# Turning the feature rows of a feature-crossing kernel two dimensions at a time, and making its row triples by loads

### Which function is being tuned?

```python
e = jnp.stack([tbl_0[ids[:, 0]], ..., tbl_38[ids[:, 38]]], axis=1)     # B, 39, 16
x0 = e
z0 = jnp.einsum('bid,bjd->bdij', x0, x0).reshape(B, D, F0 * F0)
cur0 = relu(jnp.einsum('bdk,kl->bld', z0, W0))                         # W0: 1521 x 128
next_h, direct0 = jnp.split(cur0, 2, axis=1)                           # 64 and 64
z1 = jnp.einsum('bid,bjd->bdij', x0, next_h).reshape(B, D, F0 * 64)
cur1 = relu(jnp.einsum('bdk,kl->bld', z1, W1))                         # W1: 2496 x 128
z = jnp.sum(jnp.concatenate([direct0, cur1], axis=1), axis=-1)
h = jnp.concatenate([z, dense_ctx], axis=1)
h = relu(h @ W_top1 + b_top1); h = relu(h @ W_top2 + b_top2)
y = h @ W_top3
```

### Which lines change?

- The unit is laid out as 60 rows per dimension (39 features and the first 21 again), and one transpose turns two dimensions at once (120 rows): 4 transposes per unit instead of 8. ScalarE copies 120 x 512 out of PSUM instead of 128 x 1024. HBM holds 60 rows per unit, written in two stores with runs of 128 numbers.
- The triples (a feature and its next two) are made when they are loaded, by an access pattern in which three rows overlap. The first ring tile, which was the copied tile itself, is now loaded as well. Ring tiles have 126 rows instead of 128.
- The ids of tile 0 are loaded by themselves and first, the tables of the one-hot reads after the ids have landed, and the weights after the second of those tables.
- Tile 0 reads 16 fields by one-hot matmuls as before, tile 1 only 8, so that GpSimd gathers 23 and 31 tables instead of 23 and 23.
- The one-hot ids are laid out in 128 x 512 instead of 8 x 1024 pieces, and the innermost dimension of the masked products is the one that is summed.

```diff
-WRAP = 6
-RING = SH * 59 + 1
+RING = 60
+ROWS = 3 * (P // 3)
+PAIRS = DH // 2
-HOT_TILES = 2
-HOT = 16
+HOT_GROUPS = (4, 2)
...
+            def ring(u, first, rows):
+                x = x_rows[u, first:first + rows // SH, :]
+                return bass.AP(x.tensor, x.offset, [[C, rows // SH], [C, SH], [1, C]])
+
             def load_base(u, c):
...
-                first = SH * TURNED[c]
-                src = x_rows[u, first:first + ROWS0:SH, :].unsqueeze(1).to_broadcast([F, SH, C])
+                src = x_rows[u, TURNED[c]:TURNED[c] + F, :].unsqueeze(1).to_broadcast([F, SH, C])
                 sp.dma_start(base[c][0:ROWS0, :], src).then_inc(base_loaded[c], 16)
-                sp.dma_start(base[c][ROWS0:P, :], x_rows[u, EXTRA[c]:EXTRA[c] + P - ROWS0, :]).then_inc(base_loaded[c], 16)
+                sp.dma_start(base[c][ROWS0:ROWS, :], ring(u, EXTRA[c] // SH, ROWS - ROWS0)).then_inc(base_loaded[c], 16)
...
-                sp.dma_start(more[t], x_rows[u, 3 * SH * t:3 * SH * t + P, :]).then_inc(more_loaded[t - 1], 16)
+                sp.dma_start(more[t][0:ROWS, :], ring(u, SH * t, ROWS)).then_inc(more_loaded[t], 16)
...
             load_base(0, 0)
+            load_more(0, 0)
...
-            sp.dma_start(ids_all[:, :, :], ids.bitcast(U32)).then_inc(ids_loaded, 16)
...
+            sp.dma_start(ids_all[:, 0:1, :], ids[:, 0:1, :].bitcast(U32)).then_inc(ids_loaded, 16)
+            sp.dma_start(hot_row[0], hot_ids[0].bitcast(U32)).then_inc(hot_ids_loaded[0], 16)
             sp.dma_start(hot_const[:, :], hot_consts).then_inc(hot_const_loaded, 16)
+            sp.dma_start(hot_row[1], hot_ids[1].bitcast(U32)).then_inc(hot_ids_loaded[1], 16)
+            sp.dma_start(ids_all[:, 1:TILES, :], ids[:, 1:TILES, :].bitcast(U32)).then_inc(ids_rest_loaded, 16)
             sp.dma_start(ident[:, :], ident_in).then_inc(ident_loaded, 16)
+            sp.wait_ge(hot_tab_loaded[1], 16)
...
-                for d in range(DH):
-                    last = nc.tensor.transpose(half(psA, u)[:, d * P:(d + 1) * P], emb_spread[:, d, 0:P], ident[:, :])
+                for q in range(PAIRS):
+                    pair = emb_spread[:, 2 * q:2 * q + 2, :].rearrange("p d g -> p (d g)")
+                    last = nc.tensor.transpose(half(psA, u)[0:2 * RING, q * P:(q + 1) * P], pair, ident[:, :])
...
-            for q in range(HOT_GROUPS):
-                spread_hot(0, q)
-            for q in range(HOT_GROUPS):
-                find_hot(0, q)
-            for q in range(HOT_GROUPS):
-                spread_hot(1, q)
-            for q in range(2):
-                find_hot(1, q)
+            for t in range(HOT_TILES):
+                for q in range(HOT_GROUPS[t]):
+                    spread_hot(t, q)
+                for q in range(HOT_GROUPS[t]):
+                    find_hot(t, q)
             pe.wait_ge(ident_loaded, 16)
             turn_x(0)
-            for q in range(2, HOT_GROUPS):
-                find_hot(1, q)
             turn_x(1)
...
-                act.wait_ge(wrapped, u // 2 + 1)
...
-                src = bass.AP(e.tensor, e.offset + DH * (u % 2), [list(e.ap[0]), [1, DH], [D, P // SH + 1], [D, SH]])
-                dst = emb_spread[:, :, :].rearrange("p d (f b) -> p d f b", b=SH)
-                nc.scalar.activation(dst, src, ACT.Copy).then_inc(spread, 1)
+                for g, count in ((0, F), (F, RING - F)):
+                    src = emb[t % 2][:, 0:count * D].rearrange("p (g d) -> p d g", d=D)[:, DH * (u % 2):DH * (u % 2) + DH, :]
+                    op = nc.scalar.activation(emb_spread[:, :, g:g + count], src, ACT.Copy)
+                op.then_inc(spread, 1)
...
-                nc.scalar.activation(x_ring[:, :], half(psA, u), ACT.Copy).then_inc(x_kept, 1)
+                nc.scalar.activation(x_side[:, :], half(psA, u)[0:2 * RING, 0:BANK], ACT.Copy).then_inc(x_kept, 1)
                 act.wait_ge(x_kept, u + 1)
-                act.dma_start(x_rows[u, 0:P, :], x_ring[:, :]).then_inc(x_stored, 16)
-                act.dma_start(x_rows[u, P:RING, :], x_ring[P - ROWS0:RING - ROWS0, :]).then_inc(x_stored, 16)
+                for n in range(2):
+                    dst = x_rows[u, :, :].rearrange("g (q n b) -> n g q b", n=2, b=P)[n]
+                    src = x_side[n * RING:(n + 1) * RING, :].rearrange("g (q b) -> g q b", b=P)
+                    act.dma_start(dst, src).then_inc(x_stored, 16)
...
+            act.wait_ge(hot_ids_loaded[0], 16)
+            for q in range(len(HOT_BITS)):
+                cols = slice(HOT_COL[q], HOT_COL[q + 1])
+                act.dma_start(hot_tab[:, cols], hot_tables[:, cols]).then_inc(hot_tab_loaded[q], 16)
...
-                if s == 0:
-                    dve.wait_ge(x_kept, u + 1)
                 if t == 0:
                     dve.wait_ge(base_loaded[c], 32 * u + 32)
-                elif c == 0:
-                    dve.wait_ge(more_loaded[t - 1], 16 * u + 16)
-                make(at0(u, s), C, base[c], more[t])
+                if c == 0:
+                    dve.wait_ge(more_loaded[t], 16 * u + 16)
+                make(at0(u, s), base[c], more[t])
...
+            cut_hot(0)
+            mask_hot(0)
+            for q in range(HOT_GROUPS[0]):
+                make_hot(0, q)
+            cut_hot(1)
+            mask_hot(1)
+            choose_hot(0)
             dve.wait_ge(w0_loaded, 32)
```

More of the change, by code:

```diff
@@ L48 @@
 QUAD = P // 4
-HOT_TILES = 2
-HOT = 16
+HOT_GROUPS = (4, 2)
 HOT_BITS = (3, 3, 4, 4)
-HOT_GROUPS = len(HOT_BITS)
-HOT_F = HOT // HOT_GROUPS
-HOT_COL = [sum(HOT_F * D << b for b in HOT_BITS[:q]) for q in range(HOT_GROUPS + 1)]
+HOT_F = 4
+HOT = HOT_F * len(HOT_BITS)
+HOT_TILES = len(HOT_GROUPS)
+HOT_COL = [sum(HOT_F * D << b for b in HOT_BITS[:q]) for q in range(len(HOT_BITS) + 1)]
 FP = mybir.dt.float32
@@ L92, with shape_of @@
 WHOLE_NO = {place: n for n, place in enumerate(WHOLE_AT)}
+HALF_AT = {at0(u, STEPS0 - 1) for u in range(UNITS)} | {at1(u, 1) for u in range(UNITS)}
+RING_AT = {at0(u, s) for u in range(UNITS) for s in range(STEPS0 - 1)}
 SPLIT_NO = {place: n for n, place in enumerate(SPLIT_AT)}
+def shape_of(place):
+    half = place in HALF_AT
+    return ROWS if place in RING_AT else P, BANK if half else C
 def tower(nc, ids, tables, hot_ids, hot_tables, hot_consts, ident_in, dense_t, w0_a, w0_b, w1_whole, w1_split, top, top_small, y):
@@ L142, in tower @@
         half_b = sb_loop("half_b", [P, BANK])
-        emb = [sb_loop(f"emb{n}", [P, (F + WRAP) * D]) for n in range(2)]
-        emb_spread = sb_loop("emb_spread", [P, DH, SH * (P // SH + 1)])
+        emb = [sb_loop(f"emb{n}", [P, F * D]) for n in range(2)]
+        emb_spread = sb_loop("emb_spread", [P, DH, RING])
         h_quad = [[sb_loop(f"h_quad{n}_{k}", [P, C]) for k in range(2)] for n in range(2)]
@@ L165, in tower @@
         hot_tab = x_lay[:, 0:3 * C]
-        hot = x_lay[:, 3 * C:5 * C]
+        hot = [x_lay[:, 3 * C:5 * C], x_lay[:, 5 * C:6 * C]]
         hot_part = [z[n][:, :] for n in range(2)]
-        hot_row = [bases[:, n * C:(n + 1) * C].bitcast(U32) for n in range(2)]
-        hot_high = [x_ring[:, :].bitcast(U32), h_pair[:, :].bitcast(U32)]
-        hot_highf = [h_quad[0][n][:, :] for n in range(2)]
+        hot_row = [bases[:, n * C:n * C + BANK].bitcast(U32) for n in range(2)]
+        hot_high = [x_ring[:, n * BANK:(n + 1) * BANK].bitcast(U32) for n in range(2)]
+        hot_highf = [h_pair[:, n * BANK:(n + 1) * BANK] for n in range(2)]
         hot_ones = hot_const[:, 0:P]
@@ L210, in tower @@
         gathered = [sem(f"gathered{n}") for n in range(2)]
-        hot_ids_loaded = sem("hot_ids_loaded")
+        spread = sem("spread")
+        hot_ids_loaded = [sem(f"hot_ids_loaded{t}") for t in range(HOT_TILES)]
         hot_const_loaded = sem("hot_const_loaded")
-        hot_tab_loaded = [sem(f"hot_tab_loaded{q}") for q in range(HOT_GROUPS)]
+        hot_tab_loaded = [sem(f"hot_tab_loaded{q}") for q in range(len(HOT_BITS))]
         hot_cut = sem("hot_cut")
@@ L227, in tower @@
         base_loaded = [sem(f"base{n}_loaded") for n in range(2)]
-        more_loaded = [sem(f"more{n}_loaded") for n in range(1, 3)]
+        more_loaded = [sem(f"more{n}_loaded") for n in range(3)]
         half_a_loaded = sem("half_a_loaded")
@@ L259, in hot_out @@
         def hot_out(t, q):
-            first = HOT_COL[q] if q < 3 else 0
-            ps = psB if t or q < 3 else psA
+            if t:
+                return psB[:, C + q * BANK:C + (q + 1) * BANK]
+            ps, first = (psB, HOT_COL[q]) if q < 3 else (psA, 0)
             return ps[:, first:first + HOT_COL[q + 1] - HOT_COL[q]]
@@ L287, in load_halves @@
                     for f, rows in runs:
-                        src = x_rows[u, SH * f:SH * (f + rows - 1) + 1:SH, :]
+                        src = x_rows[u, f:f + rows, :]
                         for n in range(2):
@@ L421, in product @@
                     cs = slice(c * BANK, (c + 1) * BANK)
```

(96 more changed lines are left out.)

109 lines of the change are left out of this document (49 added, 60 removed).

### What did one profiled run look like?

One profiled execution on the slowest core, in us unless ns is written; L12 is line 12 of the kernel. 1 busy time (PEld: TensorE's weight loads), 2 busy tenths in 40 slices (PEclk: granted clock), 3 DMA queues, 4 the chain that ended last, 5 costly groups with the idle time before them and its releaser, 6 DMA issues.

```text
span 1542.2 us, 15261 instructions
## 1 busy us (share of the span) xinstructions
PE 1472.3 (95%) x4576; PEld 808.5 (52%) x4576; DVE 1404.9 (91%) x1319; ACT 841.0 (55%) x865; POOL 953.8 (62%) x596
## 2 busy tenths in 40 slices
PE   4279999999999999999999999999999999999999
PEld 3134555555555555555555555555555555555565
DVE  6268999999999999999999999999999999999971
ACT  1045555666665555666665555565566555565544
POOL 6585876878587876878587876878587870000000
PEclk9579999999999999999999999999999999999999
DMA  4198988889888888889888888889888887877600
GB/s 133 24 235 224 222 211 205 207 206 222 206 216 203 206 212 206 207 206 222 206 215 201 206 205 216 206 204 219 211 208 208 210 208 206 202 202 189 171 0 1
DMA packets 124483, 295.61 MB, mean 192 GB/s; under 512 B 37760, under 2 KB 47504, under 8 KB 124272
## 3 DMA queue, kind: packets, MB, share of 16 engines
q1 hardware_dynamic: 98352, 264.84, 69.1%
q10 hardware_dynamic: 7104, 24.91, 4.9%
q0 software_dynamic: 18944, 4.89, 2.9%
HBM read 271.14 MB, written 23.34 MB: 191 GB/s over the span
## 4 chain that ended last, share of the span: by engine, by line
PE 88%; issue 4%; DVE 4%; another core or an unknown queue 2%; ACT 1%; DMA 0%; DVEq 0%; ACTq 0%; SPq 0%
PE psB L422 41%; PE psA L422 14%; PE psB L440 7%; PE psB L447 6%; PE psB L443 6%; PE psA L430 2%; PE psB L430 2%; PE psA L440 2%; PE psA L443 2%; PE psA L447 2%; PE psA L414 2%; DVE z L746 1%; DVE z_lo L754 1%; DVE z_split L746 1%
## 5 line engine op out<-in xcount | busy, mean ns | idle before, releaser
L402 POOL DMA_INDIRECT emb<-in_tbl,ids_all x592 | 953.6, 1611 | 313.5 <-issue 175.9
L422 PE MATMUL psB<-z,w 128*128 128x512 f32 x1536 | 689.6, 595 | 3.6 <-DVE z L746 3.6
L641 ACT ACTIVATE z_hi<-z_split 128x1024 fp32r<-128x1024 f32 x288 | 304.9, 1059 | 487.3 <-DVE z_split L746 424.6
L422 PEld LDWEIGHTS psB<-z,w 128*128 128x128 f32 x1536 | 288.9, 190 | 367.0 <-issue 335.2
L746 DVE TENSOR_TENSOR z<-h_quad,x_lay 128x1024 f32<-128x1024 f32 x352 | 417.5, 1216 | 16.8 <-issue 12.0
L754 DVE TENSOR_TENSOR z_lo<-z_split,z_hi 128x1024 fp32r<-128x1024 f32 x288 | 351.7, 1221 | 0.9 <-ACT z_hi L641 0.9
L746 DVE TENSOR_TENSOR z_split<-h_quad,x_lay 128x1024 f32<-128x1024 f32 x224 | 271.0, 1221 | 0.5 <-ACT h_quad L621 0.5
L621 ACT ACTIVATE h_quad<-psA 32x1024 f32<-32x1024 f32 x256 | 259.5, 1014 | 3.8
L422 PE MATMUL psA<-z,w 128*128 128x512 f32 x512 | 244.1, 600 | 10.4 <-issue 7.5
L440 PE MATMUL psB<-z_hi,w_hi 128*128 128x512 f32 x448 | 158.6, 435 | 0.0
L422 PEld LDWEIGHTS psA<-z,w 128*128 128x128 f32 x512 | 97.6, 191 | 110.0 <-issue 104.4
(11 more groups left out here) (81 smaller groups left out, 878.7 us busy)
## 6 DMA issues: line engine op xcount, KB each, us to landing
x_lay<-x_rows SPq DMA_DIRECT2D x1152, 128.0 KB
x_more<-x_rows SPq DMA_DIRECT2D x64, 512.0 KB
bases<-x_rows SPq DMA_DIRECT2D x64, 468.0 KB
x_rows<-x_ring ACTq DMA_DIRECT2D x32, 512.0 KB
x_lay<-x_rows SPq DMA_DIRECT2D x64, 256.0 KB
emb<-in_tbl,ids_all POOLq DMA_INDIRECT x592
x_last<-x_rows SPq DMA_DIRECT2D x64, 128.0 KB
x_rows<-x_ring ACTq DMA_DIRECT2D x32, 200.0 KB
```

The lines of the kernel that those rows point to most:

```text
L402: nc.gpsimd.indirect_dma_start(emb[t % 2][:, f * D:(f + 1) * D], None, tables[f], bass.IndirectOffsetOnAxis(ids_all[:, t, f:f + 1], 0)).th ...
L422: mm = nc.tensor.matmul(ps[:, cs], w, z[WHOLE_NO[place] % NZ][0:k, cs], start=first, stop=last)
L641: nc.scalar.activation(z_hi[n % NS][0:k, :], z_split[n % NS][0:k, :], ACT.Copy).then_inc(z_hi_made, 1)
```

### How long did it take before?

| | before |
|---|---|
| median of 3 runs | 1544.88 us (1542.62 to 1545.07) |
| profiled execution | 1543.98 us, span 1542.2 us |
| TensorE (PE) busy | 1472.3 us, 95% |
| VectorE (DVE) busy | 1404.9 us, 91% |
| ScalarE (ACT) busy | 841.0 us, 55% |
| GpSimd (POOL) busy | 953.8 us, 62% |
| mean granted TensorE clock | 0.981 |
| chain that ended last | PE 88%, issue 4%, DVE 4%, unknown queue 2%, ACT 1% |
| moved by DMA | 295.61 MB, 192 GB/s on average |

### What happened to the run time?

| | before | changed |
|---|---|---|
| median of 12 runs | 1543.96 us (1541.4 to 1546.34) | 1551.12 us (1549.07 to 1578.95) |
| profiled execution | 1543.98 us, span 1542.2 us | 1553.28 us, span 1551.5 us |
| TensorE busy | 1472.3 us, 95% | 1454.2 us, 94% |
| VectorE busy | 1404.9 us, 91% | 1390.0 us, 90% |
| GpSimd busy | 953.8 us, 62% | 984.6 us, 63% |

What follows compares the result with a forecast made beforehand. TensorE's queue was taken to bound each unit at about 43 us, with VectorE close behind. 1544.9 - 13 (steady stage) - 4 + 1 (start-up), rounded, gave 1528 us, range 1498 to 1546.

Steps and rivals of the forecast that it cites:

- I take this stall to stay about where it is: Start-up: ScalarE, ready at 38.6 us, still copies only at about 70.56, VectorE goes on at 69.10; no change counted.
- that case (1539): Start-up: if the stall hangs on the last gather, eight more gathers end 10 us later; gain about 6 us.
- 4 us off after the stall, 1 us back for the load of the first ring tile: Start-up: smaller copy and two dropped one-hot groups save some 4 us; load before the first product costs perhaps 1.
- The steady stage: All 32 units: four fewer transposes save TensorE 0.51 us a unit, 16 us; VectorE's limited room leaves 13 counted.
- DMA at 85% may bring every unit's loads too late: Rival, every unit: short-run stores and added load delay loads about 1 us, some 1560 us; chance of slower 0.13.

### Why was the prediction wrong?

The prediction was 1528 us, 16 us faster. The kernel got 7 us slower (1551.12 against 1543.96 us, ratio 1.0052, 1.0033 to 1.007).

**The main cause** is the start-up. In the kernel before, ScalarE copies the first turned unit out of PSUM only at 70.56 us, though TensorE's transposes are recorded at 38.8 to 40.7: TensorE's signals reach the waiting engines late while GpSimd gathers tile 1, and this copy comes some 7 to 9 us after the last of these gathers is issued. The change gives tile 1 eight more gathers (31 instead of 23), one every 1.25 us. With that part alone in the kernel before, the last gather came 9.7 us later, the copy 11.0 us later, and the kernel took 1556.0 us (ratio 1.0081, 1.0055 to 1.0107), at least as much as the whole change costs. With the gathers of tile 1 held back until the copy, the kernel before copied at 39.57 and took 1515.98 us (ratio 0.9839, 0.9805 to 0.9873). So the wait came with the gathers, and a longer row of gathers made it longer. Why gathers do this stays open.

Point by point:

- **"I take this stall to stay about where it is": this step failed.** The prediction saw the 32 us wait before the first copy and put nothing down for what the change does to it. The wait ended at 69 to 70.6 us before and at 77 to 79.2 us after. The first gather came 2.4 us earlier (2.81 instead of 5.24 us), so that the last of the 54 gathers came 6.4 us later instead of 10, and the copy 8.6 us later. That the wait could hang on the last gather stood in the prediction as a case that costs 10 us and leaves a gain of 6. The link was right and its price near; the total of that case (1539) was too low, since the next two points were counted wrongly too.
- **"4 us off after the stall, 1 us back for the load of the first ring tile": failed.** From the copy to VectorE's first product it was 10.5 us before and 12.5 after, so nothing was saved and 2 us were added. The one-hot work that went away was over by 78.2 us in the kernel before (its last reductions start at 74.61 and take 3.62 us), before the loads let the first product start at 81.09, so it had cost nothing. The smaller copy did save 0.4 us (its store begins 0.62 us after the copy starts, 1.05 before). The loads took it back: from the first of them to the first product it was 5.5 us before and 7.8 after, and VectorE starts with the first ring tile's load, issued at 85.72. Which part of these 2.3 us is the added load, and which the new shape of the others, was not tried.
- **The first layer of unit 0: not counted.** From the first product to the copy of the first layer's output it was 14.8 us before and 21.9 after. With the gathers of tile 1 held back until that copy, so that none ran beside this layer, one run of the changed kernel needed 15.4 us. So 6.5 us of the loss go away with the gathers. In the changed kernel matmuls recorded until 109.7 us let ScalarE go on only at 113.58, so 3.9 us are a late signal again; the rest is in TensorE's recorded work, which ends 18.0 us after the first product instead of 14.8. The kernel before had gathers beside this layer too, and there the signal came at once (copy at 95.90 for matmuls recorded until 95.85); why it does not in the changed kernel is open.
- **The steady stage: right in kind, too large.** The prediction took 0.51 us a unit off TensorE, 16 us over 32 units, and, because VectorE is nearly full, counted 13. Measured are 43.28 us a unit before and 42.92 after, 0.36 us, which is 11.5 us over 32 units (9.6 between units 3 and 30). With every transpose made twice the unit went back to 43.29 us, so the term is that of the transposes. Part of the 0.51 was never there: half as many transposes take 2.4 us in four units and not half of 4.1, so TensorE's turn got shorter by 0.43 us a unit. VectorE is busy 197.34 us of 200 now, 196.10 before; that it takes the missing 0.07 us a unit was not tried.
- **"DMA at 85% may bring every unit's loads too late": did not happen.** The DMA share rose to 0.90 in the window 600:800, and the units still got shorter.

The difference of the two profiled spans (1551.5 and 1542.2) adds up so: copy of unit 0 +8.6, to the first product +2.0, to the first layer's output of unit 0 +7.1, to that of unit 3 +1.2, from there to unit 30 -9.6, in all +9.3 us. The prediction had -3 for the first two of these (and its own sum, 1544.9 - 13 - 4 + 1, is 1528.9).

The change's new order of ids and one-hot reads has a share in the start-up that the prediction did not count either. With the gathers of tile 1 held back in both kernels, the changed one still copied unit 0 8.7 us later (48.29 against 39.57), and VectorE waited 12.72 us for a one-hot read that TensorE has on record by 15.0 us, now beside the gathers of tile 0. No run takes this order back alone.

TensorE's clock does not explain the wait. In the changed kernel it was granted 0.53 on average from 20 to 40 us, with TensorE busy for 2.17 us of these 20, and 0.50 from 50 to 70 us, its lower level of 1.2 GHz; a matmul group of 8 records takes 2.1 us there, which is far from the 16.75 us that VectorE waits. The Trainium skill, "TensorE: Matmul & The Clock Gate", section "What's actually happening", has an idle TensorE at 1.2 GHz and a busy one at 2.4, and the trace agrees, with 0.50 in the idle stretch and 1.00 from 600 to 800 us.

A port of the on-chip memory that gathers and TensorE would share is another cause to think of. In the runs, what hangs on TensorE came up to 37 us late beside gathers, and at once without them (copy at 39.57 for a turn recorded until 39.5); no run shows whether TensorE's own work or only its signal was held. The Trainium skill, "SBUF — State Buffer", section "Who interferes with whom", lets only VectorE and GpSimd contend for a shared pair of ports, and says that "PE and ACT never wait on anyone". By that rule it is no port, and no run here contradicts it.

### What carries over to other kernels?

An engine that waits for "remote" or an unknown queue long after its producer is recorded as done is worth a run of its own before anything is changed around it: holding 23 gathers back by one wait made the kernel before 1.6% faster here (ratio 0.9839, some 25 us), more than twice what the four transposes saved in every unit gained (11.5 us over 32 units). Count what a change adds to the busy queue in the start-up, even if its result is needed much later; eight gathers of 1.25 us each, whose rows nobody waited for yet, cost 0.8% (ratio 1.0081). And work removed beside a wait that ends later saves nothing: two one-hot groups fewer gained no time, as the loads for the first product ended last.

### What did the runs show of the hardware?

TensorE's signals came 16 to 37 us late while a long row of indirect gathers ran in the start-up. In the kernel before, transposes recorded by 40.7 us let ScalarE go at 70.56, and with eight more gathers in tile 1 those recorded by 44.5 let it go at 81.60; with the gathers of tile 1 held back until that copy, a turn recorded by 39.5 us let it go at 39.57. In the changed kernel with the same hold, matmuls recorded by 78.7 us let ScalarE go at 96.47, now at 192 GB/s in all:

```profile
79.00:96.00 17.00, 0.00 (x0) 0.00 (x0) 0.00 (x0) 0.00 (x0) 12.94 (x14) 0.60 0.85 192
```

What exactly holds the signal stays open. It is not a lack of other traffic alone: 16 extra loads at 248 GB/s, which ran until 50 us, changed nothing (copy at 70.59). Nor does the signal always wait for the gathers to end: at 96.47 they went on every 1.25 us. It is not the gathers alone either: in the kernel before with the hold the gathers ran from 40.87 us on beside the whole first layer of unit 0, and there its output was copied 15.3 us after the first product; and in the steady stage of the changed kernel GpSimd is busy with them for 156.80 of 200 us while TensorE shows no gap. In the long waits seen here TensorE stood mostly without recorded work; whether that is a condition was not tried. The trace cannot tell whether the matmuls themselves ran late or only their signals, since the ends of matmuls are modelled. It does show that the semaphore itself was raised late: at 70.53 us in the kernel before, and at 96.45 in the changed kernel with the hold, for copies at 70.56 and 96.47.

A turn's result stored in runs of 128 numbers also takes longer to issue: the two stores of unit 0 hold ScalarE's queue for 2.36 us, against 0.34 and 0.61 us for the two stores in whole rows before.
